# Splitting the first modality's value products into three passes on high and low parts

## The edit

The first modality's four chunks join the list of split chunks. So ScalarE makes four more high parts and GpSimd four more low parts, and each copy into the memory of `qk` also waits for the eight bias products that read `qk`. The lists of calls of all engines are put in another order.

```diff
-        SPLIT_VO = [(1, e) for e in range(EC)]
+        SPLIT_VO = [(m, e) for m in (0, 1) for e in range(EC)]
...
             scores(0)
             scores(1)
-            row_terms()
             project(2)
             turn_z2(2)
+            turn_z2(3)
+            row_terms()
             key_term(1)
-            turn_z2(3)
             row_term_columns()
             project(3)
             output_weights(0)
             scores(2)
+            scores(3)
             turn_probs(0)
-            scores(3)
             output_weights(1)
+            output_weights(2)
             turn_probs(1)
-            output_weights(2)
+            context(0)
+            turn_probs(2)
             output_weights(3)
-            turn_probs(2)
-            context(0)
             context(2)
...
             turn_y(1)
+            linear(0)
             turn_y(2)
-            linear(0)
+            turn_y(3)
             linear(1)
-            turn_y(3)
...
             def hi_vo(m, e):
                 act.wait_ge(vo_loaded[m][e // 2], 16)
                 act.wait_ge(M_full, 2 * DC)
+                act.wait_ge(bias_products, 2 * EC)
...
             def hi_fc(c):
                 act.wait_ge(fc_loaded, 16)
                 act.wait_ge(M_full, 2 * DC)
+                act.wait_ge(bias_products, 2 * EC)
...
             bias_product(1, 1)
+            bias_product(1, 2)
             evict_t(0)
+            bias_product(1, 3)
             evict_t(1)
-            bias_product(1, 2)
             evict_z2(0)
             evict_z2(1)
             hi_M(1, 0)
+            hi_vo(0, 3)
             hi_M(1, 1)
-            bias_product(1, 3)
-            query_product(1, 0)
             hi_M(1, 2)
             hi_M(1, 3)
+            query_product(1, 0)
             query_product(1, 1)
+            hi_vo(0, 0)
             query_product(1, 2)
+            hi_vo(0, 2)
             query_product(1, 3)
+            evict_z2(2)
             row_terms()
+            hi_vo(0, 1)
+            hi_vo(1, 2)
             hi_vo(1, 0)
+            hi_fc(0)
             hi_vo(1, 1)
-            evict_z2(2)
+            hi_vo(1, 3)
+            evict_z2(3)
             exp(0)
...
             sum_products(0)
+            sum_bias_products(1)
             rstd_ctx(1)
-            sum_bias_products(1)
+            lo_vo(0, 3)
+            lo_vo(0, 0)
             sum_products(1)
+            lo_vo(0, 2)
+            lo_vo(0, 1)
             lo_vo(1, 0)
             lo_vo(1, 2)
             lo_vo(1, 1)
             lo_vo(1, 3)
...
```

More of the change, by code:

```diff
@@ L651, in _ @@
             bias_product(0, 1)
-            bias_product(0, 2)
             hi_z1(0, 0)
             hi_z1(0, 1)
+            bias_product(0, 2)
             hi_z1(0, 2)
@@ L661, in _ @@
             query_product(0, 0)
+            bias_product(0, 3)
             query_product(0, 1)
-            bias_product(0, 3)
             query_product(0, 2)
@@ L677, in _ @@
             hi_M(1, 0)
+            hi_vo(0, 3)
             hi_M(1, 1)
-            bias_product(1, 3)
-            query_product(1, 0)
             hi_M(1, 2)
             hi_M(1, 3)
+            query_product(1, 0)
             query_product(1, 1)
+            hi_vo(0, 0)
             query_product(1, 2)
+            hi_vo(0, 2)
             query_product(1, 3)
+            evict_z2(2)
             row_terms()
+            hi_vo(0, 1)
+            hi_vo(1, 2)
             hi_vo(1, 0)
+            hi_fc(0)
             hi_vo(1, 1)
-            evict_z2(2)
+            hi_vo(1, 3)
+            evict_z2(3)
             exp(0)
[L691 to L694, removed]
+            hi_WA(0)
             normalise(0)
-            evict_probs(0)
[L697 to L703, removed]
+            exp(1)
+            hi_fc(1)
+            normalise(1)
+            hi_WA(1)
+            exp(2)
+            evict_probs(0)
             hi_WA(2)
             normalise(2)
-            hi_fc(2)
             evict_probs(1)
-            hi_fc(3)
+            exp(3)
             evict_probs(2)
+            normalise(3)
+            hi_c(0)
             hi_WA(3)
-            normalise(3)
+            hi_c(1)
+            evict_probs(3)
             hi_row(0)
[L713 to L716, removed]
             hi_c(2)
@@ L719, in _ @@
             hi_c(3)
+            hi_row(1)
             centre_y(0)
             constant_row(1)
+            hi_fc(2)
             hi_y(0)
+            hi_fc(3)
             centre_y(1)
@@ L923, in _ @@
             lo_z1(1, 3)
+            norm_ctx(0)
             ctx_moments(1)
             key_term(0)
-            norm_ctx(0)
             output_row(0, 0)
@@ L937, in _ @@
             norm_ctx(1)
-            row_max(1)
+            output_row(1, 1)
             key_term(1)
-            output_row(1, 1)
             evict_t(2)
             row_terms()
+            evict_t(3)
+            row_max(1)
+            exp_biases(0)
             output_row(1, 2)
-            exp_biases(0)
             exp_biases(1)
+            invert(0)
+            row_max(2)
             output_row(1, 3)
-            invert(0)
-            evict_t(3)
             lo_WA(0)
+            row_max(3)
             invert(1)
-            row_max(2)
+            shift_row(0)
+            linear_row(0)
             exp_biases(2)
-            linear_row(0)
-            shift_row(0)
-            row_max(3)
+            lo_fc(0)
             exp_biases(3)
-            lo_fc(0)
             lo_WA(1)
+            linear_row(1)
             invert(2)
+            lo_fc(1)
+            invert(3)
             lo_WA(2)
-            linear_row(1)
+            shift_row(1)
             linear_row(2)
+            shift_row(2)
             linear_row(3)
-            shift_row(1)
             lo_WA(3)
-            invert(3)
-            shift_row(2)
+            lo_c(0)
             shift_row(3)
-            lo_fc(1)
-            lo_c(0)
             lo_c(1)
@@ L973, in _ @@
             residual(0)
+            lo_c(3)
             y_moments(0)
+            residual(1)
             lo_fc(2)
-            lo_c(3)
-            residual(1)
+            residual(2)
             y_moments(1)
-            residual(2)
             lo_y(0)
+            lo_fc(3)
+            residual(3)
             y_moments(2)
-            lo_fc(3)
+            y_moments(3)
             lo_y(1)
-            residual(3)
-            y_moments(3)
             lo_y(2)
+            result(0)
             lo_y(3)
-            result(0)
             result(1)
@@ L1077, in _ @@
             lo_row(0)
+            residual_row(0)
             lo_row(1)
-            residual_row(0)
             residual_row(1)
-            add_linear_row(0)
+            rstd_y(0)
             residual_row(2)
             residual_row(3)
-            rstd_y(0)
+            add_linear_row(0)
+            add_linear_row(1)
+            add_linear_row(2)
             rstd_y(1)
             rstd_y(2)
-            add_linear_row(1)
-            add_linear_row(2)
+            rstd_y(3)
             add_linear_row(3)
-            rstd_y(3)
 def kernel(**inputs):
```

## The computation

```python
def _cma(x1, x2, ln1_g, ln1_b, ln2_g, ln2_b, Wq, bq, Wk, bk, Wv, bv, Wo, bo):
    scale = Wq.shape[1] ** (-0.5)                  # 512
    x1n = _ln(x1, ln1_g, ln1_b)                    # (16, 256, 512)
    x2n = _ln(x2, ln2_g, ln2_b)                    # (16, 256, 256)
    q, k, v = x1n @ Wq + bq, x2n @ Wk + bk, x2n @ Wv + bv
    attn = softmax(einsum('bqe,bke->bqk', q, k) * scale)
    return einsum('bqk,bke->bqe', attn, v) @ Wo + bo

output = _cma(text, audio, ...) + _cma(text, video, ...) + text
return _ln(output, ln_g, ln_b) @ fc_W + fc_b + output
```

## Baseline

| | before |
|---|---|
| time, median of 2 runs | 98.5 us (98.23 to 98.76) |
| profiled execution | 98.66 us, span of its slowest core 96.9 us |
| TensorE (PE) busy | 91.9 us, 95% |
| TensorE weight loads (PEld) | 75.0 us, 77% |
| VectorE (DVE) | 56.6 us, 58% |
| ScalarE (ACT) | 45.3 us, 47% |
| GpSimd (POOL) | 37.7 us, 39% |
| granted TensorE clock | 0.996 to 1.000 on all cores |
| PE waits | 1.1 us for VectorE's constants, 0.7 us for a load, 0.4 us for `z1T` |

### Its profile

The page is one execution under the profiler, slowest core; times in us unless marked ns, Lnnn a source line. Parts: engine busy times, 40 slices in busy tenths (PEclk is TensorE's granted clock), DMA queues, the critical chain, the costliest instruction groups (busy, mean ns, idle before and its releaser), DMA issues.

```text
span 96.9 us, 1392 instructions; the slowest of 8 cores (95.8 to 96.9 us)
## 1 busy us (share of the span) xinstructions
PE 91.9 (95%) x460; PEld 75.0 (77%) x460; DVE 56.6 (58%) x128; ACT 45.3 (47%) x96; POOL 37.7 (39%) x48
## 2 busy tenths in 40 slices
PE   5997999998999999999999999999999999999980
PEld 5995688987989857885588747888887788888880
DVE  1006467974879799296004984993609737731931
ACT  5022339505368925609829947939523244152000
POOL 6000200399540465702990000007390499982000
DMA  1899999999999800000000000000000000000272
GB/s 29 247 238 298 286 283 321 341 335 294 310 323 296 313 11 0 7 0 0 0 0 0 0 0 0 0 0 0 0 7 0 0 0 0 3 0 0 86 269 85
DMA packets 4477, 10.62 MB, mean 110 GB/s; under 512 B 499, under 2 KB 755, under 8 KB 4470
## 3 DMA queue, kind: packets, MB, share of 16 engines
q1 hardware_dynamic: 4326, 10.51, 34.8%
q10 hardware_dynamic: 144, 0.02, 0.1%
HBM read 9.48 MB, written 1.05 MB: 109 GB/s over the span
## 4 chain that ended last, share of the span: by engine, by line
PE 84%; DMA 7%; DVE 4%; POOL 1%; issue 1%; ACT 0%; SPq 0%; POOLq 0%
PE turn L287 39%; PE prod L287 38%; DMA x_in<-in_x_dram 7%; DVE x_bn L762 1%; PE turn L317 1%; DVE z L770 1%; PE turn L461 1%; PE prod L370 1%; PE prod L461 1%; PE prod L422 1%; PE turn L422 1%; PE turn L370 1%; POOL x_rstd L1018 1%; DVE z L891 0%; DVE z1T L734 0%
## 5 line engine op out<-in xcount | busy, mean ns | idle before, releaser
L287 PE MATMUL prod<-qk 128*128 128x258 f32 x64 | 15.6, 393 | 0.7 <-DMA qk<-in_qk_dram 0.7
L287 PEld LDWEIGHTS prod<-qk 128*128 128x128 f32 x64 | 12.2, 198 | 2.6 <-DMA qk<-in_qk_dram 1.1
L287 PE MATMUL turn<-z1T,M 128*128 128x256 f32 (+1 forms) x72 | 12.4, 326 | 0.4 <-DVE z1T L734 0.4
L287 PEld LDWEIGHTS turn<-z1T,M 128*128 128x128 f32 x72 | 10.4, 188 | 1.9 <-issue 0.6
L997 POOL TENSOR_TENSOR vo_lo<-vo,vo_hi 128x770 fp32r<-128x770 f32 x4 | 7.2, 1824 | 5.8 <-ACT vo_hi L545 5.8
L1000 POOL TENSOR_TENSOR u_prod<-u_prod 128x514 f32<-128x514 f32 x6 | 7.0, 1161 | 6.0 <-ACT u_prod L545 5.7
L545 ACT ACTIVATE u_prod<-qk 128x257 f32<-128x257 f32 x8 | 4.0, 513 | 8.1 <-DMA qk<-in_qk_dram 7.3
L997 POOL TENSOR_TENSOR row_parts<-c_row,row_parts 128x512 fp32r<-128x512 f32 x1 | 1.3, 1270 | 15.3 <-ACT row_parts L545 15.3
L287 PE MATMUL turn<-vo 128*128 128x512 f32 x16 | 7.2, 591 | 0.0
L734 DVE TENSOR_TENSOR z1T<-turn,z1T 128x256 fp32r<-128x256 f32 (+1 forms) x10 | 4.3, 472 | 4.3 <-ACT z1T L545 4.3
L1061 POOL TENSOR_TENSOR z<-z,f_row 128x512 f32<-128x512 f32 x4 | 5.1, 1295 | 3.9 <-ACT f_row L545 3.6
(11 more groups left out here) (129 smaller groups left out, 204.8 us busy)
## 6 DMA issues: line engine op xcount, KB each, us to landing
qk<-in_qk_dram SPq DMA_DIRECT2D x8, 385.0 KB, 10.6
vo<-in_vo_dram SPq DMA_DIRECT2D x4, 770.0 KB, 15.3
x_in<-in_x_dram SPq DMA_DIRECT2D x2, 512.0 KB, 8.9
fcW<-in_L_xattn_fc_W_dram SPq DMA_DIRECT2D x1, 1024.0 KB, 17.6
out_dram<-z SPq DMA_DIRECT2D x3, 256.0 KB, 2.9
z<-in_ctx_dram SPq DMA_DIRECT2D x1, 512.0 KB, 12.3
z<-in_fside_BxSxS_dram SPq DMA_DIRECT2D x1, 512.0 KB, 14.4
out_dram<-z SPq DMA_DIRECT2D x2, 128.0 KB, 1.8
```

The lines of the kernel that those rows point to most:

```text
L287: return nc.tensor.matmul(out, l, r, start=start, stop=stop)
```

## Forecast, written ahead of the run

TensorE was taken to bound the kernel where the change acts. From 98.5 us, less 1.3 us for two shorter value products, plus 0.4 us for a new wait, came 97.6 us; predicted 97.5 us, range 96.7 to 98.6 us (8 in 10).

## Measured

Slower: a run takes 10.5% more time than it did.

The kernel after takes 109.15 us (median of 11; 108.94 to 109.37), the kernel before 98.82 us (median of 10): a ratio of 1.1045, 95% interval 1.1016 to 1.1073. It is 10.3 us slower.

What follows compares the result with a forecast made beforehand.

Steps and rivals of the forecast that it cites:

- TensorE bounds this part: Where the change acts, TensorE is busy nearly every moment from 34 to 88 us; work leaving its queue shortens the span.
- a split product is shorter by 0.6 us: First modality's two value products on TensorE: each gains 0.6 us, from 3.43 us unsplit to 2.8 us for twelve split instructions.
- the other moves of the order are neutral: Engines' reordered call lists: apart from row terms now right before the key term, the moves should cost nothing; no size given.
- priced for the copy that now follows them: Between row terms and their columns: ScalarE's 0.59 us copy plus hand-over, key term covering 0.4 us, costs TensorE 0.3 to 0.5 us.
- GpSimd had slack: GpSimd, idle 4.74 us before its last three subtractions, can take four more at 1.79 us each, some 7.2 us.
- its unlikely way to slower: GpSimd's longer chain slows VectorE's normalisation, finishes 2 us late for the first value product: 99.6 us; no separate chance given.
- the second modality's low parts are ready well ahead: GpSimd's subtractions for the second modality finish well ahead of their value products on TensorE; no wait counted.
- the 1.3 us forecast: Total gain on TensorE from splitting both of the first modality's value products: 1.3 us.

## Review

### Why the prediction was wrong

The prediction was 97.5 us (its own sum gives 97.6 us), somewhat faster; it came to 109.15 us. The main cause is TensorE's granted clock after a stall that the change opened: of the 10.6 us by which a common core's span grew, 6.4 us went with a clock of 0.81 from 51 us on (1.00 is 2.4 GHz, 0.50 is 1.2 GHz), 1.7 us with a stretch at 0.50, and 2.5 us with waits less the gain (spans of 107.1, 105.5, 100.75 and 99.05 us for cores with both, with 0.81 alone, 0.50 alone and neither, against 96.5 us before). That the stall brought the 0.81 is inferred from other runs, not shown on this one.

- **That TensorE bounds this part, and that a split product is shorter by 0.6 us: right.** The product took 2.90 us instead of 3.43 us, its last few matmuls already at the lower clock; at 1.00 the spacing is 0.23 us as forecast.
- **That the other moves of the order are neutral: wrong, and this is the step that failed first.** The row terms, 2.05 us of TensorE's work, stood ahead of the turning (transposing) of the second context and gave VectorE time to normalise it. The change put them behind it, and TensorE idled 2.65 us there. The row terms were priced for the copy that now follows them (0.3 to 0.5 us forecast, 0.2 to 0.3 us measured), and not for what they had covered. With the row terms put back, the added subtractions and copies moved behind the key term's work, and the products still split, the normalisation was as slow (4.87 us) but covered, and the stall was gone.
- **That GpSimd had slack: true of its own idle time, wrong in what its work does to VectorE.** Its added subtractions run beside the normalisation, which took 4.91 us against 3.19 us before and 1.37 us for the like one with GpSimd idle for most of it. It ended 2.2 us later; with the row terms left in place that would have cost about 0.9 us, by an estimate from the timelines. The prediction named the slowed normalisation, but only in its unlikely way to slower, with 99.6 us for it, and had the value product wait there, not the turning.
- **That the clock stays 1.00: not said, but every term of the sum rests on it.** Eleven matmuls put into the idle time, with no wait removed, took the kernel from 103.0 to 104.4 us down to 101.6 to 103.6 us, leaving out the one execution at 0.81; in ten executions with these matmuls no core was at 0.81. A stall of 1.7 us put into the kernel before by its order alone, with no further product split and no work added, put 10 of 20 pairs of neighbouring cores at 0.81 and took 109 us in four of five executions, where the kernel before beside it had 0 of 28 pairs and 99.3 us. So a stall can be enough, and the split products are not needed: with them unsplit again on TensorE, 0.81 came as well, on 6 of 20 pairs on one chip and 2 of 20 on another.
- **That the second modality's low parts are ready well ahead: wrong by a little.** With the stall gone, TensorE waits 0.67 us for the last of them. That is half of the 1.3 us forecast; the rest was not traced wait by wait. The kernel without the stall is level with the kernel before (1.004, interval 0.999 to 1.009), 98.91 us at best, so in that order 97.5 us was out of reach even without the stall.

The Trainium skill, TensorE: Matmul & The Clock Gate, Part 1: The HAM clock gate, describes a peak-current limit that takes a whole die to 13/16 of the clock once a third core of it runs dense matmuls. The level agrees with the traces here (0.81). The rest does not: the kernel before kept 0.996 to 1.00 on all eight cores in its profile, with TensorE 95% busy on the slowest, and where 0.81 came it fell on neighbouring pairs, often with the other pair of the same die at 1.00 (with the 1.7 us stall, cores 0 and 1 had a mean clock of 0.898 and 0.895, cores 2 and 3 of 1.000); the measurement decides.

What stays open is how often 0.81 comes. The kernel after had it on 48 of 52 pairs where it was first timed, and on 2 of 16 and 1 of 24 later, on chips numbered 8 and 0; which chip the first timing was on is not known. A longer stall of 3.9 us in the kernel before, after which all cores went to 0.50, brought it on 0 of 16 on a third chip. The split kernel without the stall still had it on 4 of 40 pairs, on a chip numbered 0, where the kernel before had none of 52, so something besides the stall may raise the odds; and as the kernel after with its stall had it no oftener on a chip of that number (1 of 24), that run does not show that taking the stall out takes 0.81 away. That the fall in the first timing came from the stall is thus inferred from the others, not shown on the same executions.

### What to carry to other kernels

Before an independent piece of work is moved along a full engine's queue, look at what the work covers: find what the next instruction waits for, when that is ready in the old trace, and what the new neighbours do to it. On a kernel that keeps TensorE full on all cores, a stall of 2 us can cost more than 2 us, so read the granted clock of each core first and take a stall's price from a stretch behind it too. If a wait can't be removed, matmuls put into it can keep the clock: here even useless ones did, and the kernel took 1.030 instead of 1.051 of the time of the kernel before.

### What the runs showed of the hardware

- The clock of 0.81 came in pairs of neighbouring cores (0 and 1, 2 and 3, and so on): 73 pairs in 30 executions, by the mean clocks, and never one core of a pair. On one pair alone it sets the time of the kernel: 104.87 us with the six other cores' spans at 96.4 to 98.3 us.
- The clock at 0.81 stretched the spacing of split matmuls from 0.23 to 0.26 us, a factor of 1.13, less than 1/0.81 = 1.23: at 1.00 the clock is not the only thing that paces them.
- Small VectorE operations suffer from GpSimd as large ones do. Two operations on 128 x 4 elements took 3.41 us beside GpSimd's subtractions, 0.36 us in the kernel before. The Trainium skill, SBUF — State Buffer, section Who interferes with whom, says that VectorE in a two-port mode, which such a `tensor_scalar` can enter, contends with GpSimd for a port pair that one of them holds for a whole instruction while the other is blocked. The trace agrees with the blocking, though it does not show the mode: VectorE's two operations ended at 50.05 us, GpSimd's two subtractions at 50.02 us.
- A stretch at 0.50 is not needed for 0.81: in the profile after, core 5 with the same 2.6 us of idle time kept 1.00 until 0.81 came near 51 us, and spanned 105.4 us.
